# A gate-up product in two halves under VectorE's counting passes, and the open-row count one chunk earlier on TensorE

### What does this kernel compute?

```python
s = silu(einsum('bsh,ih->bsi', x, w_gate))
k = int(0.5 * I)                        # 688
_, idx = top_k(-abs(s), k)              # the k smallest of each row
s = s with the entries idx set to 0
s = s * einsum('bsh,ih->bsi', x, w_up)
return einsum('bsi,hi->bsh', s, w_down)
```

### Which lines change?

GpSimd's product of a tile is computed in two halves of 688 columns. Besides the copies of ScalarE, each half waits for a semaphore (`counting`) that VectorE raises ahead of its first and its second counting pass of the same tile. So the product of a tile is issued in the tile's own step, where it was issued at the end of the step before. TensorE's one-column count of open rows is issued between the second and the third chunk of the up projection, where it followed the third.

```diff
@@ -198,7 +198,7 @@
         xnT_done, xnT_copied = sem("xnT_done"), sem("xnT_copied")
         mm_done, mm_moved = sem("mm_done"), sem("mm_moved")
         mag_ready, guess_parts, guess_ready = sem("mag_ready"), sem("guess_parts"), sem("guess_ready")
-        product_ready = sem("product_ready")
+        counting, product_ready = sem("counting"), sem("product_ready")
         open_ready, open_counted = sem("open_ready"), sem("open_counted")
         act_ready = sem("act_ready")
         actT_done, actT_copied = sem("actT_done"), sem("actT_copied")
@@ -290,9 +290,12 @@
 
                 if t.below(TILES):
                     pool.wait_ge(mm_moved, t.n * (2 * NC) + 2 * NC)
-                    pool.sem_inc(pace, 1)
-                    nc.gpsimd.tensor_tensor(up[:, t.parity, :], gate[:, t.parity, :], up[:, t.parity, :], ALU.mult)\
-                        .then_inc(product_ready, 1)
+                    for half in range(2):
+                        cols = slice(half * (I // 2), (half + 1) * (I // 2))
+                        pool.wait_ge(counting, t.n * 2 + half + 1)
+                        pool.sem_inc(pace, 1)
+                        nc.gpsimd.tensor_tensor(up[:, t.parity, cols], gate[:, t.parity, cols],
+                                                up[:, t.parity, cols], ALU.mult).then_inc(product_ready, 1)
 
             def inverse_roots(t):
 
@@ -386,6 +389,8 @@
                     if n == 0:
                         at = guess[:, t.parity, :]
                     else:
+                        if n <= 2:
+                            dve.sem_inc(counting, 1)
                         after(V.tensor_scalar(work[:], m, at[:, 0:1], 0.0, ALU.is_le, ALU.add,
                                               accum_out=at[:, 1:2]))
                     along(V.tensor_scalar(low[:], at[:, 1:2], float(DROP), None, ALU.is_lt))
@@ -450,7 +455,7 @@
                 dve.sem_inc(pace, 1)
                 after(V.tensor_copy(any_open_int[0:1, :], mix_bank[0:1, 0:1]))
                 wait(dve, actT_done, t.n * NR)
-                dve.wait_ge(product_ready, t.n + 1)
+                dve.wait_ge(product_ready, t.n * 2 + 2)
                 dve.sem_inc(pace, 1)
                 along(V.scalar_tensor_tensor(act[:, 0:I], mag[:, t.parity, :], cut[:], up[:, t.parity, :],
                                              ALU.is_gt, ALU.mult))
@@ -619,12 +624,13 @@
                         last = T_.transpose(xt_bank[:, c * P:(c + 1) * P], xn[:, c * P:(c + 1) * P], ident[:])
                     last.then_inc(xnT_done, 1)
 
-            def project(t, w, first):
+            def project(t, w, first, parts):
                 if not t.below(TILES):
                     return
                 if first == 0:
                     pe.wait_ge(xnT_copied, t.n + 1)
-                for j, (a, b) in enumerate(CH):
+                for j in parts:
+                    a, b = CH[j]
                     if not t.looped and t.n == 0 and (first == 0 or j == 0):
                         pe.wait_ge(gate_in[j] if first == 0 else up_in, 16)
 
@@ -701,10 +707,11 @@
 
             def step(tile):
                 turn_x2(tile(-2))
-                project(tile(1), w_gate, 0)
+                project(tile(1), w_gate, 0, range(NC))
                 route(tile(-2))
-                project(tile(1), w_up, NC)
+                project(tile(1), w_up, NC, range(NC - 1))
                 count_open(tile(0))
+                project(tile(1), w_up, NC, range(NC - 1, NC))
                 turn_act_and_down(tile(0))
                 turn_dense(tile(-2))
                 turn_x(tile(2))
```

### What did one profiled run look like?

The page is one execution under the profiler, slowest core; times in us unless marked ns, Lnnn a source line. Parts: engine busy times, 40 slices in busy tenths (PEclk is TensorE's granted clock), DMA queues, the critical chain, the costliest instruction groups (busy, mean ns, idle before and its releaser), DMA issues. The chain is left out here.

```text
span 2041.1 us, 22075 instructions
## 1 busy us (share of the span) xinstructions
PE 1717.5 (84%) x6418; PEld 1149.7 (56%) x6418; DVE 1582.0 (78%) x2341; ACT 899.8 (44%) x1914; POOL 903.5 (44%) x670
## 2 busy tenths in 40 slices
PE   7998888888894569889889889898898998866687
PEld 3444444444442457667667667677676676543543
DVE  4777877777784229898998898998888888897555
ACT  3233333233320146665655656555655556552211
POOL 1112111111111037766766766766667667673111
PEclk9999999899996689999999999999999999899799
DMA  8000000000000220020110300200200201100301
GB/s 290 11 11 31 16 17 31 16 16 16 21 11 11 72 94 1 1 104 1 59 56 7 109 1 11 104 1 11 105 1 12 103 1 45 59 21 0 126 27 57
DMA packets 40015, 86.05 MB, mean 42 GB/s; under 512 B 8337, under 2 KB 9617, under 8 KB 39889
## 3 DMA queue, kind: packets, MB, share of 16 engines
q1 hardware_dynamic: 39888, 84.60, 11.8%
HBM read 71.75 MB, written 12.85 MB: 41 GB/s over the span
## 5 line engine op out<-in xcount | busy, mean ns | idle before, releaser
L1002 POOL TENSOR_TENSOR c_state<-c_dtx,c_B_all 128x1024 f32<-128x1024 f32 x256 | 601.0, 2357 | 120.5 <-PE c_y L1269 116.7
L1163 DVE TENSOR_TENSOR_SCAN c_decay<-c_decay,c_state 128x1024 f32<-128x1024 f32 x256 | 586.7, 2292 | 82.9 <-ACT c_decay L1065 45.5
L1269 PE MATMUL c_y<-c_state,c_ident 128*128 128x256 f32 x2048 | 511.2, 395 | 131.7 <-DVE c_state L1165 131.7
L1065 ACT ACTIVATE c_decay<-c_dt,c_A_neg 128x256 f32<-128x256 f32 x1024 | 426.1, 464 | 265.5 <-DVE c_state L1165 261.2
L1269 PEld LDWEIGHTS c_y<-c_state,c_ident 128*128 128x128 f32 x2048 | 391.2, 195 | 222.7 <-DVE c_state L1165 155.7
L1165 DVE TENSOR_TENSOR c_state<-c_decay,c_C_all 128x1024 f32<-128x1024 f32 x256 | 313.4, 1224 | 8.8
L1298 PE MATMUL c_front<-c_xnT,c_in_proj 128*128 128x256 f32 x976 | 240.7, 393 | 16.8 <-ACT c_xc L1096 11.2
L1298 PEld LDWEIGHTS c_front<-c_xnT,c_in_proj 128*128 128x128 f32 x976 | 186.6, 195 | 62.8 <-issue 16.0
L300 POOL TENSOR_TENSOR a_rstd<-a_var_eps,a_minus_half 128x3 f32<-128x3 f32 x21 | 17.9, 854 | 414.9 <-DVEq L502 414.9
L675 PE MATMUL a_down_bank<-a_w_down,a_actT 128*128 128x512 f32 x352 | 183.1, 674 | 2.3 <-ACT a_actT L590 2.3
L633 PE MATMUL a_mm<-a_w_gate,a_xnT 128*128 128x512 f32 (+1 forms) x384 | 152.2, 553 | 2.8 <-DMA a_w_gate<-w_gate 1.5
(11 more groups left out here) (243 smaller groups left out, 1951.8 us busy)
## 6 DMA issues: line engine op xcount, KB each, us to landing
c_B_all<-bc_rows SPq DMA_DIRECT2D x32, 512.0 KB, 8.2
c_C_all<-bc_rows SPq DMA_DIRECT2D x32, 512.0 KB, 8.9
a_x_in<-x SPq DMA_DIRECT2D x16, 256.0 KB, 2.7
c_in_proj<-in_proj SPq DMA_DIRECT2D x2, 2048.0 KB, 15.8
a_x_res<-x SPq DMA_DIRECT2D x16, 256.0 KB, 2.7
x_after_router<-a_x_out SPq DMA_DIRECT2D x16, 256.0 KB, 2.1
c_x_in<-x_after_router SPq DMA_DIRECT2D x8, 512.0 KB, 10.9
c_x_res<-x_after_router SPq DMA_DIRECT2D x8, 512.0 KB, 11.5
```

What stands on the lines that cost most here:

```text
L1002: X.tensor_tensor(state[:, g, :].rearrange("p (n l) -> p n l", n=GN), a, B_all[:, parity, g * GN:(g + 1) * GN, :], ALU.mult).then_inc(inpu ...
L1065: last = A.activation(decay[g % 2][:, n, :], dt[:, j % 2, :], ACT.Exp, scale=A_neg[:, j, g * GN + n:g * GN + n + 1])
L1163: V.tensor_tensor_scan(hidden, hidden, state[:, g, :], 0.0, ALU.mult, ALU.add).then_inc(scanned, 1)
L1269: last = T_.matmul(y_bank[j % 2][:, 0:L], ident[:], state[:, g, n * L:(n + 1) * L], start=(g == 0 and n == 0), stop=(g == G - 1 and n == G ...
```

### How fast was the old version?

| what | us |
|---|---|
| median of 3 runs (2042.05 to 2047.8) | 2043.11 |
| the profiled execution, its time | 2042.92 |
| its span | 2041.1 |
| busy TensorE, VectorE, ScalarE, GpSimd in it | 1717.5, 1582.0, 899.8, 903.5 |
| VectorE masked product L455, x16: shortest, median, longest | 1.650, 3.080, 4.511 |
| GpSimd product L294, x16: shortest, median, longest | 3.078, 3.084, 4.537 |
| VectorE counting pass L389, 128x1376 | 1.65 |
| the stretch 340.87 to 381.73 us: TensorE busy, VectorE busy | 35.59, 28.61 |
| VectorE's stand before the read of the count (L451), in the two steps of a loop pass | 2.16 and 2.85 |
| VectorE's stand before the logits (L468), in the same two steps | 0.22 and 2.88 |
| VectorE's stand before the search (L380), in the same two steps | 3.21 and 0.26 |
| ScalarE's copies of the last two chunks of the up projection (L571) start at | 350.20 and 352.57 |

### What did the forecast say?

The prediction bound looped tiles by VectorE's chain (35.8 us) in the step opening a pass and about 33.3 us in the other; 51 us in the loop plus 15 us outside made 66 us, forecast 1977 us, range 1964 to 2010.

### Did it help?

The kernel now needs 3.7% less time.

The changed kernel takes 1971.49 us (median of 4 runs, 1960.60 to 1975.36) against 2045.26 us before (4 runs, 2042.05 to 2047.80): a ratio of 0.9632, 95% interval 0.9587 to 0.9676. It is faster by 3.7%.

What follows compares the result with a forecast made beforehand.

Steps and rivals of the forecast that it cites:

- both parts: Tiles of the MLP stage: product moved off the masked product, count one chunk (2.37 us) earlier; both on the path releasing TensorE.
- the open step: Counting passes of VectorE: GpSimd's half product, about 1.6 us, should fit under a pass of 1.65 us without holding it up.
- the case that each pass is held up: Counting passes each held up for a half: VectorE's chain grows by 3.2 us, about 20 us of gain is left.
- its own chains: VectorE's looped-tile work with waits taken out: 35.8 us in the step opening a loop pass, 32.3 us in the other.
- The looped tiles: Eight tiles of the hardware loop: 35.8 and 33.3 us in turn, mean 34.5, 6.3 us less in each.
- the 51 forecast: Gain in us over the loop's eight tiles, at 6.3 us less in each.
- VectorE's chain of 40.86 us: Looped tile before the change, from which 2.87 us of collision and 2.16 us for the count were taken, giving 35.8.
- the whole stand of 2.16 us: VectorE's wait for the open-row count in the step opening a loop pass, taken off its chain in full.
- TensorE's 33.15 us: TensorE's own chain per tile at full clock: 35.39 us less a stand of 2.24 us.
- The tiles outside the loop: Seven full tiles of the stage outside the loop: from 35.4 to about 33.3 us each, 15 us together.
- The slower end: Halves hold up passes and small steps and are stretched: tiles 42 us in loop, 37 outside, about 2060 us; slower 0.03.

### Why was the prediction right?

The prediction was 1977 us with a range of 1964 to 2010; measured were 1971.5. Point by point:

**The main cause: TensorE waited in each looped tile for a masked product that GpSimd had stretched and that began late; now GpSimd doesn't meet it, and it begins earlier.** VectorE's masked product ran 4.51 us in the loop's eight tiles because GpSimd's gate-up product of the next tile started 0.01 to 0.02 us ahead of it; now it takes 1.65 us in all sixteen. TensorE's stand ahead of the transposes that need it falls from 67.6 to 19.6 us over the sixteen tiles. Behind a stand of 5.3 us the transposes and first down matmuls ran at the half-rate clock (granted clock 0.50 of full speed, which is 1.2 GHz, from 357.92 to 359.89 us); the same matmuls now cost less. These are the groups of TensorE before (first fence: count, busy us and mean ns of one, idle before them and its releaser) and after (second fence):

```profile
L675 PE MATMUL a_down_bank<-a_w_down,a_actT 128*128 128x512 f32 x352 | 183.1, 674 | 2.3 <-ACT a_actT L590 2.3
...
L633 PE MATMUL a_mm<-a_w_up,a_xnT 128*128 128x512 f32 (+1 forms) x384 | 151.2, 550 | 0.0
L661 PE MATMUL a_tp<-a_ident,a_act 128*128 128x128 f32 x176 | 33.9, 343 | 67.6 <-DVEq L462 67.6
```

```profile
L681 PE MATMUL a_down_bank<-a_w_down,a_actT 128*128 128x512 f32 x352 | 163.4, 614 | 4.1 <-ACT a_actT L595 4.1
L639 PE MATMUL a_mm<-a_w_up,a_xnT 128*128 128x512 f32 (+1 forms) x384 | 155.1, 554 | 0.0
...
L667 PE MATMUL a_tp<-a_ident,a_act 128*128 128x128 f32 x176 | 27.1, 292 | 19.6 <-DVEq L467 19.6
```

The stand is 48.0 us less, the down matmuls 19.7 and the transposes 6.8. The up projection, into which the count is now put, gives back 3.9, the stand before the down matmuls 1.8, the gate projection 1.0. The groups overlap a little and don't add up exactly; the whole of TensorE in the stage does, before (first fence) and after (second fence), as stretch, its length, busy us of each engine with its instructions, granted clock, DMA share and GB/s:

```profile
0.00:676.30 676.30, 564.98 (x1632) 283.65 (x1632) 489.48 (x1350) 198.13 (x364) 107.91 (x81) 0.91 0.11 38
```

```profile
0.00:606.00 606.00, 542.06 (x1632) 270.44 (x1632) 449.91 (x1350) 197.44 (x363) 101.22 (x96) 0.95 0.13 43
```

Of the 70.3 us by which the stage ends earlier, 47.4 are time in which TensorE did nothing (111.3 to 63.9), and 22.9, a third, are the same 1632 matmuls at a higher granted clock, 0.95 instead of 0.91. Over the loop alone the clock rose from 0.92 to 0.98.

**That both parts lie on TensorE's path** was right, and they are worth about the same. With the halves under the counting passes alone the stage ended 34.1 us earlier (whole kernel 2006.4 us), with the earlier count alone 38.9 us (2002.9 us), with both 70.3. The prediction named both and did not say how they share; that the count would be the smaller part, as was expected before these runs, was wrong. The halves did nearly all of their work in the loop's eight tiles (32.5 of 34.1 us). The earlier count did 22.7 us of its 38.9 there, where it also lets the masked product be done before GpSimd starts in every other tile, and 16.2 outside, where it takes away TensorE's stand of 2.2 us in nearly every tile.

**That the counting passes are not held up** was the open step, since no row before showed one beside a product of GpSimd. It was right: a pass takes 1.645 to 1.648 us in all 64 cases of the changed kernel, beside a half of 1.65 us or not, and with the product left whole it took no longer beside 3.10 us of GpSimd. The Trainium skill says the same (SBUF — State Buffer, "Who interferes with whom"): a VectorE instruction with at most one SBUF input, outside the two-port modes, doesn't contend with GpSimd, and the form of tensor_scalar that writes out its accumulator is not one of those that enter such a mode. The traces agree, and also with the other half of that rule: two-tensor steps (the masked product, 4.51 for 1.65 us; a one-column step, 1.20 for 0.22 us) and the plain tensor_scalar of 512 columns (3.34 for 0.55 us) are held up until GpSimd has ended. The prediction marked what is held up as reading two tensors or running at twice the rate of a counting pass; the second mark is not in these rows, since the plain tensor_scalar alone takes 0.55 us for 512 columns, 1.07 ns a column against 1.20. Its 20 us of gain for the case that each pass is held up was also too low by its own chains: 35.8 and 32.3 us with 3.2 us added to each are 39.0 and 35.5, which saves 29 us over the eight looped tiles.

**The looped tiles, put at 35.8 and 33.3 us in turn,** were a little too small: they took 36.46 and 34.49. Over the eight tiles the miss is smaller than that pair's, as the first and the last took 33.17 and 32.99: the stretch gave 46.8 us instead of the 51 forecast. Two terms of the sum were mis-sized. The first: from VectorE's chain of 40.86 us the whole stand of 2.16 us for the count was taken off, though 0.26 us of such a stand remain behind VectorE's own last instruction; and the two signals to GpSimd cost 0.16 us each ahead of a counting pass. 40.86 - 2.87 - 1.90 + 0.32 is 36.4. The second: TensorE's 33.15 us are a chain at the full clock. In the step that opens a pass TensorE still stands 3.2 us for VectorE, and after that the clock falls once more: the first eight down matmuls take 5.04 us, where behind no stand they take 3.70 (granted clock 0.73 and 1.00 in the two), as these rows of the timeline of TensorE after show:

```profile
355.56 5.04 PE L681 MATMUL a_down_bank<-a_w_down,a_actT 128*128 128x512 f32 x8
```

```profile
390.05 3.70 PE L681 MATMUL a_down_bank<-a_w_down,a_actT 128*128 128x512 f32 x8 [0.24 <-ACT a_actT L595]
```

That the time still fell below the prediction is due to the tiles outside the loop.

**The tiles outside the loop, put at 15 us,** gave 23.5 us (70.3 less 46.8). The step was mis-sized because 35.4 us was read off one pair of tiles behind the loop and taken for all. In that pair the clock did not fall behind TensorE's stand of 2.24 us. In other tiles it did, behind the same stand; these are TensorE's first eight down matmuls of the tile at 121.77 us (granted clock 0.68) and of the one at 195.94 us (1.00), both before the change:

```profile
125.01 5.37 PE L675 MATMUL a_down_bank<-a_w_down,a_actT 128*128 128x512 f32 x8 [0.39 <-ACT a_actT L590]
...
199.18 3.67 PE L675 MATMUL a_down_bank<-a_w_down,a_actT 128*128 128x512 f32 x8 [0.39 <-ACT a_actT L590]
```

The tile with the slow ones took 37.08 us. That is 33.13, which the same tile takes after the change without a stand, with 2.24 of stand and 1.70 of slower matmuls. The prediction had put the clock's part at nothing outside the loop, and the change takes it away with the stand. Ahead of the loop the masked products began 35.30, 36.25, 37.08, 37.09 and 35.80 us apart (at 50.22, 85.52, 121.77, 158.85, 195.94 and 231.74 us); after the change 31.27, 32.77, 33.13, 33.14 and 33.71. With the 2.3 us of the very first tile that stretch alone gave 19.8 us. The two misses, 4 us too much and 8.5 us too little, partly cancelled, so the total is nearer to the forecast than its two parts; that is luck.

**The slower end,** halves that hold up the passes and are stretched, did not come: GpSimd's halves take 1.65 us each, as it works undisturbed.

### What carries over to other kernels?

When two engines collide, look first for what the loser holds up: moving GpSimd's product from the masked product to the next normalisation kept the collision at 2.8 us and still saved 24 us, because TensorE waits directly for the one and not for the other. In the step that VectorE's chain sets, the collision was still paid for. Then put the intruder under work that it can't hold up, cut to the length of that work; here that was a reduction with one tensor input. And a small matmul whose result another engine needs is worth issuing in the middle of a long one as soon as its own input is there: one chunk earlier was worth as much as the collision. Price a stand of TensorE with what follows it: a stand of 2.2 us cost 3.9 us in a tile where the clock fell behind it, and 2.2 where it did not.

### What did the runs show of the hardware that was not expected?

Which engine loses is settled by less than 0.1 us. Before the change the masked product took 4.51 us in the loop and 1.65 outside it, with the same code: outside, VectorE had 0.18 us between the read of the count and the masked product and started 0.07 us ahead of GpSimd; inside it had 0.27 us, and started 0.01 to 0.02 us behind it. Where VectorE won, GpSimd's product was the one stretched, to 4.53 us, for 3.08. This is in line with a sentence of the Trainium skill (SBUF — State Buffer, "Who interferes with whom"): "Issue order, not op shape, decides who blocks."

A one-column instruction that reads two tensors is held up like a long one: with the product left whole it took 1.20 us for 0.22, until GpSimd's product ended, and three one-column steps just ahead of it, which read one tensor each, were not held up.

One collision is left, before the change and after: in 11 tiles VectorE's normalisation of the input of a later tile takes 1.53 to 1.57 us instead of 0.55 beside GpSimd's sum of 128x512, which takes 1.27 us. In the step that VectorE sets this lies in its chain; moving it was not tried.

A stand of TensorE of 3.2 us was followed by different clocks in the same kernel: in the tile at 354.24 us its eight transposes took 1.40 us (granted clock 0.73), and in the one at 425.19 us 1.09, as at full rate (1.00), though the first eight down matmuls behind it took 5.39 us instead of 3.70. Behind stands of 2.2 to 2.5 us these matmuls took 3.7 us in some tiles and 5.0 to 5.4 in others. After the stands of 5.3 to 5.6 us in the loop before the change all of the transposes took 1.96 to 1.97 us. What sets the moment at which the clock falls was not tried here, nor was a loop without VectorE's stand of 3.2 us at its start, which is what TensorE now waits for.
